# Attention with a paged cache, then three LoRA layers: the output weights are loaded earlier, into the cached keys' place

## The chip, the cores and the metric

One core of one Trainium2 chip. The metric is the device time of one execution in microseconds (us). The engines are PE (TensorE), DVE (VectorE), ACT (ScalarE), POOL (GpSimd) and SP (SyncE, which here only issues transfers). All transfers run on the core's 16 DMA engines.

## The reference

64 sequences of 32 tokens, width 512. Cut to what matters:

```
# layer 0: attention with a paged cache; D=128, 32 query heads, 8 key heads, 64 pages of 32 keys
q, k, v = x @ Wq.T, x @ Wk.T, x @ Wv.T            # then rmsnorm and rope on q and k
k_all = concat([k_cache[block_table], k])         # 16 pages (512 keys) and 32 new ones
v_all = concat([v_cache[block_table], v])
p = softmax(mask(q @ k_all.T * SCALE))            # cached keys at or beyond the length are masked
x = x + (p @ v_all).reshape(b, s, 32 * 128) @ Wo.T
# layers 1 to 3: low-rank adapters chosen per sequence, two of them with a base product
x = x + x @ W1.T + b1 + (x @ A1[id1].T) @ B1[id1].T
x = x + (x @ B2[id2].T) @ A2[id2].T
x = x + x @ W3.T + b3 + 2 * (x @ A3[id3]) @ B3[id3]
```

Everything is in fp32. Big products are split: a value is rounded to a high part, the rest is its low part, and three matmuls (high by high, low by high, high by low) stand for one.

## The kernel before

The program is three blocks, one after the other, each with one instruction stream per engine and a barrier between blocks.

`project` makes v, k and q. The weights come in 512-column chunks (1 MB each, two buffers), x is kept whole in SBUF as high and low parts (it arrives in 8 pieces through `xstage`; `x_lo_ready` counts the split pieces). A unit is one chunk by one tile of 128 tokens: 12 matmuls into one of 8 PSUM banks. The 32 units of v come first: ACT copies the bank into one of the two slots of `vout`, SP stores the slot to a scratch tensor in memory (256 KB, 128 rows of 2 KB). ACT's copy of unit n waits for the store of unit n-2, and PE's unit g waits for the copy of unit g-8. In between ACT and DVE split the next chunk's weights, a quarter each at the units 3, 6, 9 and 12 of a chunk (`split_next`). The key and query units follow, with their norm and rotation. POOL has nothing to do until the first of these needs its `rinv`.

`attend` goes over 64 sequences of 8 units (a key head with its 4 query heads). Per sequence SP loads the queries, the new keys and 16 cached pages into `kqraw`; from the ninth sequence on the pages come from `kcache`, a copy of the whole key cache in SBUF (64 KB a partition), which is loaded in 8 parts of 1 MB during the first eight sequences. POOL gathers the values, four indirect transfers of 128 rows of 4 KB. ACT and DVE split keys and queries, PE makes scores (`score`), DVE masks, ACT exponentiates, PE turns the probabilities (`turn_probs`) and multiplies them by the values (`weigh`). ACT copies half a sequence's result into `oT` (`group_out`), and SP stores it (`store`); a copy waits for the store of the sequence before. `sequence(b)` issues the loads for b+1 and then stores b-1.

`finish` goes over 16 tiles of 128 tokens. A tile is 8 chunks of 4 heads. Per chunk the attention output is loaded (`o_raw`), split by ACT (`split_high`) and DVE (`split_low`), and multiplied by the output weights, 12 matmuls (`project_chunk`). The three adapter layers of the tile before are spread between the chunks (`chain`). In tile 0 the 32 pieces of the output weights are loaded as well, each 256 KB into one of five `stage` slots, then ACT rounds it into `woh` and DVE writes the rest into `wol`; PE's matmuls of a head in tile 0 wait for that piece (`w_lo_ready`). The two base weights follow in the same way, 4 pieces each, split in tile 1. SP's order is written out by hand: the stage loads of a chunk, then the load of the output chunk two ahead.

Of the kernel before, what the change touches and what calls it, by code (L numbers as in the profile page):

```python
# [18 lines left out]
F32 = mybir.dt.float32  # L19
# [62 lines left out]
                      base=0, pattern=[[-1, P]], channel_multiplier=1).then_inc(ready, 1)  # L82


def project(nc, ps, a, scratch):

    with ExitStack() as ctx:
        def sb(name, shape, dt=F32):
# [81 lines left out]
        @block.sync  # L170
        def _(sp):
            def load_w(chunk, par):

                wait(sp, w_lo_ready, KT * (chunk - 1))
                sp.dma_start(wraw[:, par, :, :], a["w_all"][chunk] if isinstance(chunk, int)
                             else a["w_all"][bass.ds(chunk, 1), :, :, :].rearrange("a p k n -> p (a k) n"))\
                  .then_inc(w_loaded[par], 16)

            def load_first_w():
                for kt in range(KT):  # L180
                    sp.dma_start(wraw[:, 0, kt, :], a["w_all"][0][:, kt, :]).then_inc(first_w_loaded[kt], 16)

            for piece in range(X_PIECES):
                wait(sp, x_lo_ready, piece - X_STAGES + 1)
                sp.dma_start(xstage[:, piece % X_STAGES, :, :], a["xT"][:, piece, :, :])\
                  .then_inc(x_loaded[piece % X_STAGES], 16)
                if piece == 0:
                    load_first_w()
            load_w(1, 1)

            def store(pair, j, kind):

                r = TILES * (pair - 1) + j
                t, c = 2 * j % TILES, (2 * j % PAIR) // TILES
                head = c * HPC if kind == "k" else (2 * (pair - 2) + 2 * j // TILES) * HPC
                if not isinstance(head, int):
                    head = sp.snap(head)
                wait(sp, turned, r + 1)
                for half in range(2):
                    seqs = slice(BPT * (t + half), BPT * (t + half + 1))  # L200
                    dst = scratch[kind][seqs, :, bass.ds(head, HPC), :]
                    sp.dma_start(dst.rearrange("b (c k) h s -> (b c) k (h s)", k=DB),
                                 rot_out[:, j % 2, :, HPC * half:HPC * half + HPC, :].rearrange("p k h s -> p k (h s)"))\
                      .then_inc(stored[j % 2], 16)

            def body(pair, kind):
                for n in range(PAIR):
                    t, c = n % TILES, n // TILES
                    if t == 0 and kind * 2 + c >= 1:
                        chunk = 2 * pair + c + 1  # L210
                        if not isinstance(pair, int):
                            chunk = sp.snap(chunk)
                        load_w(chunk, (c + 1) % 2)
                    if kind == 0:
                        wait(sp, v_copied, n + 1)
                        sp.dma_start(scratch["v"][P * t:P * t + P, CH * c:CH * c + CH], vout[:, n % 2, :])\
                          .then_inc(v_stored[n % 2], 16)
                    m = n // 2 - TURN_LAG
                    if n % 2 == 1 and rot_kind(kind, 2 * m):
                        store(pair, m, rot_kind(kind, 2 * m))  # L220

            over_pairs(sp, body)
            for m in range(-TURN_LAG, 0):
                store(PAIRS, m, "q")
            for par in range(2):
                sp.wait_ge(v_stored[par], 16 * V_UNITS // 2)
                sp.wait_ge(stored[par], 16 * N_DUO)
            sp.wait_ge(w_loaded[0], 16 * PAIRS)

        @block.gpsimd  # L230
        def _(pool):
            pool.dma_start(pos_i[:, :], a["seqlen_by_tile"]).then_inc(consts_loaded, 16)
            pool.dma_start(row_in_seq[:, :], a["row_in_seq"]).then_inc(consts_loaded, 16)
            pool.dma_start(inv_freq[:, :], a["inv_freq"]).then_inc(consts_loaded, 16)
            pool.dma_start(norm_w[:, 0, :], a["k_norm"]).then_inc(consts_loaded, 16)
            pool.dma_start(norm_w[:, 1, :], a["q_norm"]).then_inc(consts_loaded, 16)
            pool.memset(minus_half[:, :], -0.5).then_inc(exponent_ready, 1)
            pool.wait_ge(exponent_ready, 1)

            def invert_rms(pair, j):  # L240

                r, par = TILES * (pair - 1) + j, j % 2
                pool.wait_ge(mean_sq_ready, r + 1)
                wait(pool, rotated_ready, r - 1)
                wait(pool, normalized, r - 1)
                pool.tensor_tensor(rinv[:, par, :, :].rearrange("p u h -> p (u h)"), mean_sq[:, par, :],  # L246
                                   minus_half[:, :], ALU.pow).then_inc(rinv_ready, 1)

            def body(pair, kind):
                for j in range(PAIR // 2):  # L250
                    if kind > 0:
                        invert_rms(pair, j)

            over_pairs(pool, body)
# [231 lines left out]
            over_pairs(pe, body)  # L486


def attend(nc, ps, a, scratch):


    with ExitStack() as ctx:
# [21 lines left out]
            return 4 + (n + n // HALF_HEADS + new) % 2  # L514

        CACHE_PARTS = 8
        kcache = sb("kcache", [P, PAGES, HK, PSIZE])
        kqraw = sb("kqraw", [P, 2, BLOCKS, HK, PSIZE])
        kqhi = sb("kqhi", [P, RING, KEYS + P], F32R)
        kqlo = sb("kqlo", [P, RING, KEYS + P], F32R)  # L520
# [75 lines left out]
        def _(sp):  # L596
# [37 lines left out]
            def sequence(b, par, source, cache_part=None):  # L634

                if not is_number(b, 0, BATCH - 1):
                    load_keys(b + 1, 1 - par, par, source)
                if par == 1 and not is_number(b, BATCH - 1):
                    fetch_pages(b + 2)
                if not is_number(b, 0, BATCH - 2, BATCH - 1):  # L640
                    load_new_v(b + 2, par)
                if cache_part is not None:
                    pages = slice(PAGES // CACHE_PARTS * cache_part, PAGES // CACHE_PARTS * (cache_part + 1))
                    sp.dma_start(kcache[:, pages, :, :], a["k_cacheT"][:, pages, :, :]).then_inc(kcache_loaded, 16)
                if not is_number(b, 0):
                    store(b - 1)

# [9 lines left out]
            with sp.Fori(CACHE_PARTS // 2, BATCH // 2 - 1) as i:  # L657
                for par in range(2):
                    sequence(sp.snap(2 * i + par), par, kcache)
            sequence(BATCH - 2, 0, kcache)  # L660
            sequence(BATCH - 1, 1, kcache)
            store(BATCH - 1)
            for half in range(HALVES):
# [247 lines left out]
            over_units(pe, step, 4)  # L911


def finish(nc, ps, a, scratch, out):


    with ExitStack() as ctx:
# [10 lines left out]
        GATHERS = BPT + 1  # L928
        stage = sb("stage", [P, STAGES, HID])
        woh = sb("woh", [P, HQ, HID], F32R)  # L930
        wol = sb("wol", [P, HQ, HID], F32R)
        bwh = sb("bwh", [P, 2, KT, HID], F32R)
        bwl = sb("bwl", [P, 2, KT, HID], F32R)
        o_raw = sb("o_raw", [P, 2, BPT, QUARTER, SEQ])
# [56 lines left out]
        def piece(p, high):  # L991
            if p < HQ:
                return (woh if high else wol)[:, p, :]
            return (bwh if high else bwl)[:, (p - HQ) // KT, p % KT, :]

        def pieces_of(t, c):
            if is_number(t, 0):
                return range(QUARTER * c, QUARTER * (c + 1))
            return {0: range(HQ, HQ + KT), 2: range(HQ + KT, PIECES)}.get(c, ()) if is_number(t, 1) else ()

        def loads_of(t, c):
            if is_number(t, 0):
                return range(QUARTER * c, QUARTER * (c + 1) if c + 1 < CHUNKS else HQ + KT)
            return range(HQ + KT, PIECES) if is_number(t, 1) and c == 1 else ()


# [29 lines left out]
        def _(sp):  # L1036
# [3 lines left out]
            def tile(t, par):  # L1040
                for c in range(CHUNKS):
                    for p in loads_of(t, c):
                        wait(sp, w_lo_ready, p - STAGES + 1)
                        src = a["woT"][:, p, :] if p < HQ else a["baseT"][:, (p - HQ) // KT, p % KT, :]
                        sp.dma_start(stage[:, p % STAGES, :], src).then_inc(stage_loaded[p % STAGES], 16)
                    if not (is_number(t, TILES - 1) and c + 2 >= CHUNKS):
                        sp.wait_ge(o_lo_ready, CHUNKS * t + c + 1)
                        ahead = (t, c + 2) if c + 2 < CHUNKS else (t + 1, c + 2 - CHUNKS)
# [54 lines left out]
        def _(act):  # L1103
# [22 lines left out]
            def tile(t, par):  # L1126
                for c in range(CHUNKS):
                    for p in pieces_of(t, c):
                        act.wait_ge(stage_loaded[p % STAGES], 16 * (p // STAGES + 1))
                        act.copy(piece(p, True), stage[:, p % STAGES, :]).then_inc(w_hi_ready, 1)  # L1130
                    if c + 1 < CHUNKS:
                        split_high(t, c + 1)
                    elif not is_number(t, TILES - 1):
# [10 lines left out]
        def _(dve):  # L1144
# [49 lines left out]
            def tile(t, par):  # L1194
                for c in range(CHUNKS):
                    for p in pieces_of(t, c):
                        dve.wait_ge(w_hi_ready, p + 1)
                        dve.tensor_tensor(piece(p, False), stage[:, p % STAGES, :],  # L1198
                                          piece(p, True).bitcast(F32), ALU.subtract).then_inc(w_lo_ready, 1)
                    if is_number(t, 0) and c == 1:  # L1200
                        set_up()
                    if c + 1 < CHUNKS:
# [88 lines left out]
def build(nc, a, out):  # L1291
# [3 lines left out]
        "q": nc.dram_tensor("q_scratch", (BATCH, D, HQ, SEQ), F32, kind="Internal").ap(),  # L1295
        "o": nc.dram_tensor("o_scratch", (BATCH, D, HQ, SEQ), F32, kind="Internal").ap(),
    }
    with nc.psum_tensor("banks", [P, 8, 512], F32) as ps:
        project(nc, ps, a, scratch)
        attend(nc, ps, a, scratch)  # L1300
        finish(nc, ps, a, scratch, out)


def lay_out(x, itok_Bx16_0_63, itok_B_207_1644, itok_B_6_15, itok_B_3_7, itok_B_0_23, L0_cond_Wq, L0_cond_Wk,
# [69 lines left out]
```

## Time and profile before

| | |
|---|---|
| median of 3 runs | 2526.46 us (2523.2 to 2530.99) |
| the profiled execution | 2528.0 us, span of its instructions 2526.2 us, mean granted clock of PE 0.985 |
| `project` | 0 to about 625 us |
| `attend` | about 630 to 1926 us |
| `finish` | 1929 to 2526 us |
| busy share of the span | PE 92%, DVE 69%, ACT 65%, POOL 40% |
| memory read, written | 290.94 MB, 88.08 MB |

Times in rows are us from the span's start, unless marked ns. In a row of the timeline the first number is the start, the second the duration, and the bracket is the idle time of the engine before it with what ended it. PEld is PE's weight load. q0 is the DMA queue that POOL fills, q1 the one that SP fills.

### The profile page before, as it was taken

The page shows a single profiled execution, that of the slowest core. Times are in us where ns is not written, and L with a number is a line of the kernel's source. Part 1 is how long each engine was busy: PE and PEld are TensorE (multiplying, and loading weights), DVE is VectorE, ACT ScalarE, POOL GpSimd, SP SyncE. Part 2 cuts the span into 40 slices and gives each one's busy share as a digit, 9 for nine tenths or more (in the row PEclk, how much of TensorE's full clock was granted, in tenths as well). Part 3 has the DMA queues.
Part 4 walks back from the last instruction along what each step waited for, and adds up shares of the span by engine and source line. Part 5 has one row for each costly group of instructions (what it writes and reads, how often), then busy time and mean ns, then how long its engine had stood idle before and what let it go on. Part 6 is the DMA issues. An engine that isn't in the chain of part 4 may idle for free. (4 is left out here: it accounts for less than half of the span.)

```text
span 2526.2 us, 54024 instructions
## 1 busy us (share of the span) xinstructions
PE 2327.1 (92%) x15264; PEld 2067.3 (82%) x15264; DVE 1739.2 (69%) x3873; ACT 1646.9 (65%) x4618; POOL 1004.7 (40%) x1080
## 2 busy tenths in 40 slices
PE   8998888884689999999999999999997999999998
PEld 7876667663589999999999999999996677777776
DVE  4377777777578888888898989989886422222222
ACT  4466666775578888888888888888886422222221
POOL 0122222222444444444444544544443444444443
PEclk9999999998799999999999999999998999999999
DMA  5233333332788878878788788878885533333331
GB/s 194 85 99 108 108 93 101 100 117 86 257 312 302 290 272 285 272 268 276 266 311 280 268 286 285 296 275 287 295 271 183 175 97 96 98 96 99 96 97 61
DMA packets 418699, 495.29 MB, mean 196 GB/s; under 512 B 35986, under 2 KB 339138, under 8 KB 416068
## 3 DMA queue, kind: packets, MB, share of 16 engines
q1 hardware_dynamic: 372868, 347.19, 42.1%
q0 software_dynamic: 45760, 147.31, 16.8%
q8 instruction: 25, 0.41, 0.1%
q14 instruction: 46, 0.38, 0.0%
HBM read 290.94 MB, written 88.08 MB: 150 GB/s over the span
## 5 line engine op out<-in xcount | busy, mean ns | idle before, releaser
L881 PE MATMUL banks<-a_probsT,a_v 128*128 128x128 f32 x4096 | 545.3, 276 | 37.3 <-DMA a_v<-in_v_rows,a_vrow_now 32.4
L881 PEld LDWEIGHTS banks<-a_probsT,a_v 128*128 128x128 f32 x4096 | 498.8, 192 | 45.2 <-issue 44.3
L783 DVE TENSOR_TENSOR a_kqlo<-a_kqraw,a_kqhi 128x672 fp32r<-128x672 f32 x512 | 436.4, 853 | 38.5 <-ACT a_kqhi L721 38.3
L793 DVE CUSTOM_DVE_ANT_0 a_scores<-banks,a_mask 128x544 f32<-128x544 f32 x512 | 367.8, 718 | 126.3 <-PE banks L842 103.1
L737 ACT COPY a_probsT<-banks 128x512 f32<-128x512 f32 x512 | 301.2, 588 | 151.8 <-PE banks L856 150.6
L721 ACT CAST a_kqhi<-a_kqraw 128x672 fp32r<-128x672 f32 x512 | 381.8, 746 | 23.4 <-DMA a_kqraw<-in_k_cacheT 23.4
L730 ACT ACTIVATE a_probs<-a_scores,a_nmax 128x544 f32<-128x544 f32 x512 | 387.4, 757 | 6.1 <-DVE a_nmax L793 3.3
L840 PE MATMUL banks<-a_kqhi 128*128 128x272 f32 x1024 | 339.5, 332 | 51.8 <-DVE a_kqlo L783 51.8
L481 PE MATMUL banks<-p_wh,p_xh 128*128 128x512 f32 x768 | 306.4, 399 | 62.8 <-DVE p_by_sin L411 55.3
L246 POOL TENSOR_TENSOR p_rinv<-p_mean_sq,p_minus_half 128x8 f32<-128x8 f32 x80 | 137.4, 1717 | 473.9 <-DVE p_rotated L420 366.1
L856 PE MATMUL banks<-a_ident,a_probs 128*128 128x128 f32 x2048 | 308.7, 273 | 15.4 <-ACT a_probsT L737 14.8
L703 POOL DMA_INDIRECT a_v<-in_v_rows,a_vrow_now x256 | 274.3, 1071 | 114.7 <-issue 62.3
L1091 POOL DMA_INDIRECT f_down<-in_down,f_down_now x192 | 218.1, 1136 | 244.4 <-PE banks L1272 194.5
L481 PE MATMUL banks<-p_wh,p_xl 128*128 128x512 f32 x768 | 300.2, 391 | 0.0
L481 PE MATMUL banks<-p_wl,p_xh 128*128 128x512 f32 x768 | 299.8, 390 | 0.0
L842 PE MATMUL banks<-a_kqhi,a_kqlo 128*128 128x272 f32 x1024 | 297.1, 290 | 0.0
L841 PE MATMUL banks<-a_kqlo,a_kqhi 128*128 128x272 f32 x1024 | 296.2, 289 | 0.0
L298 ACT ACTIVATE banks<-banks,p_rinv 128x128 f32<-128x128 f32 x640 | 171.6, 357 | 150.8 <-POOL p_rinv L246 150.8
L807 DVE TENSOR_SCALAR a_probs<-a_probs,a_rsum 128x512 f32<-128x512 f32 x512 | 259.6, 507 | 0.0
L856 PEld LDWEIGHTS banks<-a_ident,a_probs 128*128 128x128 f32 x2048 | 243.4, 140 | 19.3 <-issue 18.2
L1230 PE MATMUL banks<-f_woh,f_oh 128*128 128x512 f32 x512 | 226.6, 443 | 23.2 <-DVE f_wol L1198 21.1
L481 PEld LDWEIGHTS banks<-p_wh,p_xh 128*128 128x128 f32 x768 | 144.4, 188 | 116.4 <-DVE p_by_sin L411 75.8
(120 smaller groups left out, 4438.9 us busy)
## 6 DMA issues: line engine op xcount, KB each, us to landing
a_kqraw<-a_kcache SPq DMA_DIRECT2D x880, 128.0 KB
q_scratch<-p_xstage SPq DMA_DIRECT2D x128, 256.0 KB, 2.8
a_kqraw<-q_scratch SPq DMA_DIRECT2D x64, 512.0 KB
o_scratch<-a_oT SPq DMA_DIRECT2D x128, 256.0 KB
f_o_raw<-o_scratch SPq DMA_DIRECT2D x128, 256.0 KB
a_kqraw<-in_k_cacheT SPq DMA_DIRECT2D x144, 128.0 KB
p_wraw<-in_w_all SPq DMA_DIRECT2D x12, 1024.0 KB, 5.6
v_scratch<-p_vout SPq DMA_DIRECT2D x32, 256.0 KB, 2.0
```

Of the source, the lines that this page charges most:

```text
L481: last = pe.matmul(ps[:, n % BANKS, :], x_part[:, t // X_TILES, kt, cols], w_part[:, c, kt, :], start=(kt == 0 and x_part is xh and w_part ...
L703: pool.indirect_dma_start(v[:, par, j, :], None, a["v_rows"], bass.IndirectOffsetOnAxis(ap=vrow_now[:, par, j:j + 1], axis=0))\
L721: act.copy(kqhi[:, n % RING, :].rearrange("d (j s) -> d j s", s=PSIZE), kqraw[:, par, :, n % HK, :])\
L730: act.activation(probs[:, n % SLOTS, :], scores[:, par, :], ACT.Exp, bias=nmax[:, par:par + 1], scale=-1.0, accum_out=sums[:, n % 4:n % 4 ...
L737: act.copy(probsT[:, par, :, :].rearrange("k j q -> k (j q)"), ps[:, turn_bank(n), :])\
L783: dve.tensor_tensor(kqlo[:, n % RING, :].rearrange("d (j s) -> d j s", s=PSIZE), kqraw[:, par, :, n % HK, :], kqhi[:, n % RING, :].bitcast ...
L793: dve.tensor_tensor_reduce(scores[:, par, :].rearrange("q (a k) -> q a k", a=2), ps[:, 2 * par:2 * par + 2, 0:HALF_KEYS], mask[:, (n // HK ...
L840: pe.matmul(out, kqhi[:, slot, q_cols], kqhi[:, slot, keys], start=True, stop=False)
L841: pe.matmul(out, kqhi[:, slot, q_cols], kqlo[:, slot, keys], start=False, stop=False)
L842: last = pe.matmul(out, kqlo[:, slot, q_cols], kqhi[:, slot, keys], start=False, stop=True)
L856: last = pe.transpose(ps[:, turn_bank(n), P * j:P * j + P], probs[:, n % SLOTS, P * j:P * j + P], ident[:, :])
L881: last = pe.matmul(ps[:, OUT_BANK + half, P * place:P * place + P], v[:, b_par, j, D * (n % HK):D * (n % HK) + D], probsT[:, par, j, :], s ...
```

## The change

Two internal tensors in memory are added, `k_pages` and `wo_copy`, each 128 rows of 64 KB, 8.4 MB. In `project` POOL waits until x is split and issues two copies from memory to memory: the key cache into `k_pages`, the output weights into `wo_copy`. The block ends only when both have landed. In `attend` the key cache in SBUF is now the tensor `resident`, which lives on into `finish`, and its eight parts are loaded from `k_pages`. After `sequence(62)` has been issued, SP waits until the keys of the last sequence have landed, and then issues eight loads of 1 MB (8 KB a partition) from `wo_copy` over `resident`, each with a semaphore of its own; `sequence(63)`'s store of sequence 62 comes after them. In `finish` ACT rounds a piece from its place in `resident` into `woh`, and DVE writes the rest over it (`wol` is `resident`). The five stage slots serve only the base weights, the first four of which are loaded ahead of the last chunk of tile 0.

```diff
+            pool.wait_ge(x_lo_ready, X_PIECES)
+            pool.dma_start(scratch["k_pages"], a["k_cacheT"]).then_inc(copied, 16)
+            pool.dma_start(scratch["wo"], a["woT"]).then_inc(copied, 16)
...
+            sp.wait_ge(copied, 32)
...
-        kcache = sb("kcache", [P, PAGES, HK, PSIZE])
+        kcache = resident[:, :].bitcast(F32).rearrange("p (g h s) -> p g h s", g=PAGES, h=HK)
...
-                    sp.dma_start(kcache[:, pages, :, :], a["k_cacheT"][:, pages, :, :]).then_inc(kcache_loaded, 16)
+                    sp.dma_start(kcache[:, pages, :, :], scratch["k_pages"][:, pages, :, :]).then_inc(kcache_loaded, 16)
...
             sequence(BATCH - 2, 0, kcache)
+            sp.wait_ge(kq_loaded[1], 16 * (NPP + 2) * BATCH // 2)
+            wo = resident[:, :].bitcast(F32).rearrange("p (c x) -> p c x", c=len(wo_loaded))
+            for c, loaded in enumerate(wo_loaded):
+                sp.dma_start(wo[:, c, :], scratch["wo"].rearrange("p (c h) n -> p c (h n)", c=len(wo_loaded))[:, c, :])\
+                  .then_inc(loaded, 16)
             sequence(BATCH - 1, 1, kcache)
...
-        wol = sb("wol", [P, HQ, HID], F32R)
+        wol = resident[:, :].rearrange("p (h n) -> p h n", h=HQ)
...
+        def raw(p):
+            return wol[:, p, :].bitcast(F32) if p < HQ else stage[:, (p - HQ) % STAGES, :]
...
-                return range(QUARTER * c, QUARTER * (c + 1) if c + 1 < CHUNKS else HQ + KT)
+                return range(HQ, HQ + KT) if c + 1 == CHUNKS else ()
...
-                        act.wait_ge(stage_loaded[p % STAGES], 16 * (p // STAGES + 1))
-                        act.copy(piece(p, True), stage[:, p % STAGES, :]).then_inc(w_hi_ready, 1)
+                        if p < HQ:
+                            act.wait_ge(wo_loaded[p // QUARTER], 16)
+                        else:
+                            act.wait_ge(stage_loaded[(p - HQ) % STAGES], 16 * ((p - HQ) // STAGES + 1))
+                        act.copy(piece(p, True), raw(p)).then_inc(w_hi_ready, 1)
...
-                        dve.tensor_tensor(piece(p, False), stage[:, p % STAGES, :],
-                                          piece(p, True).bitcast(F32), ALU.subtract).then_inc(w_lo_ready, 1)
+                        dve.tensor_tensor(piece(p, False), raw(p), piece(p, True).bitcast(F32), ALU.subtract).then_inc(w_lo_ready, 1)
```

## Rows read from the trace of the kernel before

**Rows 1.** Page: busy tenths of PE in 40 slices of the span.
```profile
PE   8998888884689999999999999999997999999998
```
**Rows 2.** Windows: stretch, length, busy time of each engine, PE's clock, DMA share, GB/s.
```profile
80.00:120.00 40.00, 40.00 (x179) 33.10 (x178) 8.91 (x13) 20.73 (x97) 4.96 (x3) 1.00 0.21 73
1700.00:1800.00 100.00, 98.63 (x853) 98.23 (x852) 90.81 (x255) 89.47 (x191) 48.47 (x60) 1.00 0.82 278
2000.00:2100.00 100.00, 100.00 (x467) 77.52 (x465) 27.64 (x48) 24.50 (x46) 48.98 (x51) 1.00 0.32 96
```
**Rows 3.** The chain that ended last: shares by line, and one piece of it.
```profile
by line: PE banks L1230 13.0%; PE banks L1266 3.7%; PE banks L1257 1.9%; PE banks L1272 1.6%; DMA f_stage<-in_woT 1.1%; PE banks L1247 0.8%; DVE f_wol L1198 0.3%; DMA f_o_raw<-o_scratch 0.2%; ACT f_woh L1130 0.1%; DVE f_x_now L1191 0.1%; is
...
2002.01 2.77 PE banks L1230 x12
```
**Rows 4.** Timeline of PE, end of attention and start of the last block.
```profile
1910.15 1.06 PE L881 MATMUL banks<-a_probsT,a_v 128*128 128x128 f32 x8
...
1937.20 0.77 PE L1230 MATMUL banks<-f_woh,f_oh 128*128 128x512 f32 x1 [11.63 <-DVE f_wol L1198]
...
1979.22 0.50 PE L1230 MATMUL banks<-f_woh,f_oh 128*128 128x512 f32 x1 [1.37 <-DVE f_ol L1162]
```
**Rows 5.** Timeline of DVE in tile 0 of the last block.
```profile
1932.29 0.69 DVE L1162 TENSOR_TENSOR f_ol<-f_o_raw,f_oh 128x512 fp32r<-128x512 f32 x1 [10.36 <-ACT f_oh L1108]
1936.36 2.00 DVE L1198 TENSOR_TENSOR f_wol<-f_stage,f_woh 128x512 fp32r<-128x512 f32 x3 [3.38 <-ACT f_woh L1130]
...
1942.47 0.69 DVE L1198 TENSOR_TENSOR f_wol<-f_stage,f_woh 128x512 fp32r<-128x512 f32 x1 [0.65 <-ACT f_woh L1130]
...
1945.94 0.68 DVE L1162 TENSOR_TENSOR f_ol<-f_o_raw,f_oh 128x512 fp32r<-128x512 f32 x1
...
1972.28 1.34 DVE L1198 TENSOR_TENSOR f_wol<-f_stage,f_woh 128x512 fp32r<-128x512 f32 x2 [0.39 <-ACT f_woh L1130]
```
**Rows 6.** Timeline of ACT, end of attention and start of the last block.
```profile
1921.96 0.59 ACT L751 COPY a_oT<-banks 128x512 f32<-128x512 f32 x1
...
1931.64 0.62 ACT L1108 CAST f_oh<-f_o_raw 128x512 fp32r<-128x512 f32 x1 [5.39 <-DMA f_o_raw<-o_scratch]
```
**Rows 7.** Timeline of SP's issues: six stores from sequence 61's first on.
```profile
1893.52 33.08 SPq L628 DMA_DIRECT2D o_scratch<-a_oT  x6
```
**Rows 8.** Timeline of POOL: the last sequence's first gather.
```profile
1898.27 1.02 POOL L703 DMA_INDIRECT a_v<-in_v_rows,a_vrow_now  x1 [0.82 <-POOL a_v L699]
```
**Rows 9.** DMA queues in 1868 to 1869: packets, MB, share of 16 engines' time.
```profile
q0 software_dynamic: 87, 0.34, 81.8%
q1 hardware_dynamic: 88, 0.08, 22.5%
```
**Rows 10.** DMA in 58 to 60, where chunk 2's weights (8 KB rows) arrive.
```profile
DMA packets 101, 0.83 MB, mean 414 GB/s; under 512 B 0, under 2 KB 0, under 8 KB 0
```
**Rows 11.** Page: issues of value stores, KB each, median us to landing.
```profile
v_scratch<-p_vout SPq DMA_DIRECT2D x32, 256.0 KB, 2.0
```
**Rows 12.** Windows: the value stage, and the idle seam before the last block.
```profile
40.00:45.00 5.00, 5.00 (x24) 4.14 (x23) 0.00 (x0) 0.91 (x2) 0.00 (x0) 1.00 0.27 105
...
1929.00:1932.00 3.00, 0.00 (x0) 0.00 (x0) 0.00 (x0) 0.36 (x1) 2.77 (x5) 0.50 0.64 187
```
**Rows 13.** Timeline of DVE: the last two pieces of x.
```profile
20.19 2.53 DVE L333 TENSOR_TENSOR p_xl<-p_xstage,p_xh 128x1024 fp32r<-128x1024 f32 x2 [1.55 <-ACT p_xh L269]
```
**Rows 14.** Timeline of ACT: value units 2 and 3, 4 and 5, then 8, 9 and 10.
```profile
24.13 1.15 ACT L310 COPY p_vout<-banks 128x512 f32<-128x512 f32 x2 [1.70 <-DMA v_scratch<-p_vout]
...
28.99 1.20 ACT L310 COPY p_vout<-banks 128x512 f32<-128x512 f32 x2 [3.20 <-DMA v_scratch<-p_vout]
...
34.44 0.59 ACT L310 COPY p_vout<-banks 128x512 f32<-128x512 f32 x1 [1.07 <-DMA v_scratch<-p_vout]
...
36.52 0.59 ACT L310 COPY p_vout<-banks 128x512 f32<-128x512 f32 x1 [1.49 <-PE banks L481]
...
39.24 0.59 ACT L310 COPY p_vout<-banks 128x512 f32<-128x512 f32 x1 [1.61 <-PE banks L481]
```

## What was predicted, before the result was known

> **What bounds the kernel now.** Start with the page's slices [rows 1]: TensorE (PE) is at nine tenths or near it in all but a few, which lie at the two seams. By stretches [rows 2] the three blocks differ. While the values are projected PE is busy without a gap; in attention it is 99% busy and the two vector engines 90%; in the last block PE is alone at 100%. So an edit counts where it opens or closes a gap of PE. The chain that ended last [rows 3] puts 1.1% of the span, some 27 us, on loads of the output weights. PE's own rows [rows 4] show the place: the first matmul of the last block comes at 1937.20 after 11.63 us of nothing, and short gaps follow until 1979.2.
>
> **What is removed: the staged load of the output weights.** Before, 32 pieces of 256 KB came through five stage slots and tile 0 went at their pace: VectorE's (DVE) first subtract of a piece at 1936.36, the last ending at 1973.6 with its pair [rows 5]. After, the weights lie in SBUF and only the split of the first attention output stands ahead. It comes as before: ScalarE's (ACT) cast at 1931.64 [rows 6], DVE's part ending at 1933.0 [rows 5]. From there DVE sets the pace: 32 subtracts 0.67 us apart (three in 2.00) are 21.4, seven further output splits at 0.67 are 4.7, and set-up (1943.16, where the row of 1942.47 ends, to 1945.94) is 2.8: sum 28.9, so the last piece is ready at 1961.9 and not 1973.6, 11.7 us earlier. ACT needs (32 + 7) x 0.62 = 24 us and hides. PE starts at half clock as now, but at full clock a chunk of 12 matmuls is 2.77 us [rows 3] against DVE's 4 x 0.67 + 0.67 = 3.35, so it waits for DVE soon. PE's 1.37 us at 1979.22 [rows 4], a wait for an output chunk whose load stood behind stage loads, shrinks to about 0.9, since tile 1 still splits four base pieces first. Gain: 11.7 + 0.5 = 12.2; bounds 10.5 (each DVE row at its full 0.69 and a microsecond of cold PE) and 13.1 (the whole wait goes).
>
> **What is added at the end of attention.** SP issues the eight 1 MB loads after the stores of sequence 61 (the first at 1893.52 [rows 7], the second some 2 us on) and once the last keys have landed, so from about 1896.3, with bytes from 1898.3. They put 8.4 MB on SP's queue. Two things are late by it.
> First, the gather of the last sequence's values, issued from 1898.27 on GpSimd's queue [rows 8], bytes from 1900.2. How two queues share is to be seen in one microsecond in which both had work [rows 9]: 87 packets against 88, yet 0.34 MB against 0.08 MB. The engines took packets in turn, not bytes, and a packet was one contiguous row (4 KB of values, 1 KB of keys). The new load has 8 KB rows, and rows of that size go as single packets too: 101 packets for 0.83 MB, at 414 GB/s [rows 10]. So the gather gets a third: 2.1 MB at 138 GB/s is 15.2 us, and with 1.3 us to land (a 256 KB store takes 2.0 in all [rows 11], 0.6 to 0.7 of it bytes) it is there at 1916.7. PE wants it at 1910.15 [rows 4]: 6.5 us late.
> Second, the two stores of sequence 62 stand behind the load, and ACT's next copy into their buffer, at 1921.96 [rows 6], waits for the first. 8.4 + 2.1 + 0.26 MB at 414 GB/s from 1898.3 end at 1924.3, landed 1925.6: 3.6 late. The two overlap, so I take 6.5. Lower bound 3.6 (the gather shares by bytes). Upper 8.8: PE's clock fell to half in the last seam's idle time [rows 12], and a unit (some 20 of the 853 matmuls in 100 us [rows 2], 2.3 us) costs as much again at half clock. Behind the waiting instructions stand the last group's matmuls, one store and the end of the block, all on the path. No other issue of SP is passed: the key loads, page tables and new values of the last sequence are out already.
> The end alone is 6.5 - 12.2 = -5.7.
>
> **What is added in the projection.** GpSimd waits for the last piece of x, ready at 22.7 [rows 13], and issues two copies from memory to memory, 8.4 MB each; their bytes start about 24.7. The DMA engines have room on average: 0.27 busy at 105 GB/s [rows 12]. But each of the copies' 128 rows is 64 KB contiguous on both sides. If a packet is a row here too, 64 KB packets on GpSimd's queue meet the 2 KB packets of the value stores on SP's. A value store has 128 rows, 8 on each of 16 engines, and each would wait for a 64 KB packet, of which an engine has 16 in all. While the copies run, just two value stores get through.
> Now the chain. ACT's copy of unit n waits for the store of unit n-2 (`vout` has two slots), and PE's unit g for ACT's copy of unit g-8 (eight banks). ACT has copied units 0 to 3 by 25.3 [rows 14]; stores 2 and 3 are the two that crawl, and store 3 lands when the copies end. PE gets to unit 12 and then waits for the copy of unit 5, hence for store 3. How long do the copies take? No row shows memory to memory. Lower bound: 16.8 MB at a load's 414 GB/s [rows 10], 41 us. Upper: every byte crosses the memory twice; at 414 GB/s in all, 33.6 MB take 81 us. I take 81, since a load reaches its rate with one crossing and keeps the engines 100% busy [rows 10]; nothing shows the memory carrying more.
> The Trainium skill, "DMA: Bandwidth & Descriptors", "Latency and other measured facts", has 207 GB/s per direction for copies between memory tensors whose rows lie 512 KiB apart. By it the copies would take 81 us as well; no run before this shows it.
> With 81: the copies and the two stores (1.3) end at 107.0, store 3 lands 1.3 later, ACT's copy takes 0.6, PE starts unit 13 at 108.9. Before, it started at 44.7 (unit 9 done at 36.52, then 2.72 apart [rows 14]): +64.2. Then ACT must copy units 6 to 12 before it casts the last quarter of chunk 1's weights: 7 x 1.36 (28.99 to 34.44 is four copies [rows 14]) and 0.62 + 0.69 give 119.7, where PE wants unit 16 at 117.1: +2.6, which also covers a cold restart of PE. Sum +66.8; with 41 us it is +26.8. PE is the bound of this stretch [rows 2], so nothing gives it back.
> Costed at nothing: the key cache's new source (same shape and rows, other tensor); GpSimd's two issues, as it is idle then; the wait for the copies at the block's end, long after them.
>
> **Sum.** +66.8 + 6.5 - 12.2 = +61.1 on the profiled execution's 2528.0: 2589. The median of the runs is 1.5 lower, so 2588.
>
> **Rivals.**
> Small packets: the copies go in packets no longer than any in the trace, 8 KB [rows 10]. Then a value store's 8 packets wait 8 x 0.32 us (8 KB at 414/16 GB/s) and land in 4.6 instead of 2.0 [rows 11]; with 0.95 for copy and issue the two slots turn over in 2.8 us a unit against 2.72. Eight banks hide that: 0 to 3 us. The result is the end alone, -5.7: 2522, as a median 2521. For it: no packet over 8 KB stands in the trace, and the taking in turn is seen up to 4 KB only. Against: packets followed the rows in both places [rows 9, 10]. From some 12 KB a packet up the stall outweighs the gain.
> The Trainium skill, the same page, "SWDGE vs HWDGE vs iDMA", has a packet of GpSimd's queue at preferably no more than 4096 B. By that rule this rival's time, 2521, comes out, and 8 KB packets, which were SP's, don't speak against it.
> Fast copies: 64 KB packets, but the copies run nearer a load's rate, 41 to 60 us. +26.8 to +46 - 5.7: 2548 to 2567.
> Small packets and a gather that is hidden: only the store's 3.6 counts, or nothing. -8.6 to -12.2: 2514 to 2518. Against it stands the packet count [rows 9].
> Slower still: copies below 205 GB/s, or chunk 2's weight load caught behind them as well: above 2602.
>
> **Numbers.** Forecast case 0.46 (its own range 2570 to 2602), fast copies 0.20, small packets 0.21, small packets with a hidden gather 0.08, slower still 0.05. 0.3% is 7.6 us, about what a measurement of this kernel tells from no change. Faster 0.08, same 0.21, slower 0.71. To leave no more than two in ten out, the range must reach into the small-packet case: 2519 to 2602.
>
> **What the profile after would show.** Value stores landing 20 us and more after their issue, ACT's `vout` copy waiting for them, PE idle from about 42 to 109 but for one unit, everything later shifted by some 67; the packets of GpSimd's queue there 64 KB long. PE's first value matmul of the last sequence waiting some 6 us on the gather. The first cast of `woh` right behind the first of `oh`, and tile 0 some 29 us long at DVE's pace. Wrong would be: PE without a gap up to 100 (small packets), gaps that end near 67 (fast copies), or a last block that waits on a weight load.

## The result, and the profile after

| | before | after |
|---|---|---|
| median | 2528.72 us (4 runs, 2523.2 to 2531.82) | 2566.11 us (4 runs, 2561.0 to 2568.21) |
| ratio, 95% interval | | 1.0147 [1.0122, 1.0173] |
| profiled execution | 2528.0 us, span 2526.2 | 2568.21 us, span 2566.4 |
| granted clock of PE, mean | 0.985 | 0.973 |

The change makes the kernel 1.5% slower. The prediction had 2588, with 2570 to 2602 for its forecast case; the result lies below that, in its rival "fast copies" (2548 to 2567), and so still inside the whole range of 2519 to 2602.

The page after: PE by slices, against [rows 1].
```profile
PE   6798888888198999999999999999997999999998
```
The first two slices have fallen from 8 and 9 to 6 and 7: the loss is in the first 130 us. The windows of the value stage (columns as in [rows 2]) show PE idle for most of two stretches. Where the kernel before had PE busy without a gap at clock 1.00 [rows 2], here it restarts each time at 0.50, which is 1.2 GHz, after nearly idle stretches.
```profile
42.00:56.00 14.00, 1.20 (x6) 0.66 (x4) 0.00 (x0) 0.08 (x1) 0.00 (x0) 0.70 0.94 309
57.00:61.00 4.00, 4.00 (x10) 3.09 (x10) 0.00 (x0) 0.00 (x0) 0.00 (x0) 0.50 1.32 439
61.00:79.00 18.00, 0.81 (x3) 0.32 (x1) 0.00 (x0) 0.52 (x1) 0.00 (x0) 0.59 0.79 262
79.00:83.00 4.00, 3.88 (x9) 3.11 (x10) 0.69 (x1) 2.31 (x5) 0.00 (x0) 0.50 0.43 166
```
ACT's timeline there, which answers to [rows 14]: the third store (its release is the copy at 55.92) and the fourth (78.48) are the two that crawl.
```profile
24.27 1.23 ACT L314 COPY p_vout<-banks 128x512 f32<-128x512 f32 x2 [1.67 <-DMA v_scratch<-p_vout]
25.38 0.62 ACT L269 CAST p_wh<-p_wraw 128x512 fp32r<-128x512 f32 x1
55.92 0.59 ACT L314 COPY p_vout<-banks 128x512 f32<-128x512 f32 x1 [29.91 <-DMA v_scratch<-p_vout]
78.48 1.14 ACT L314 COPY p_vout<-banks 128x512 f32<-128x512 f32 x2 [21.98 <-DMA v_scratch<-p_vout]
...
88.08 0.62 ACT L269 CAST p_wh<-p_wraw 128x512 fp32r<-128x512 f32 x1
```
PE's timeline there: unit 12 waits for the one copy, unit 13 for the other. Unit 13 started at 44.5 before.
```profile
56.65 0.77 PE L485 MATMUL banks<-p_wh,p_xh 128*128 128x512 f32 x1 [13.45 <-ACT p_vout L314]
79.12 0.80 PE L485 MATMUL banks<-p_wh,p_xh 128*128 128x512 f32 x1 [17.31 <-ACT p_vout L314]
...
90.24 0.39 PE L485 MATMUL banks<-p_wh,p_xh 128*128 128x512 f32 x1
```
The last of these rows is the first matmul of unit 16. It has no bracket, and neither has any row between 79.12 and there: PE did not wait again. DVE had the last quarter of that unit's weights ready at 89.43:
```profile
88.74 0.69 DVE L332 TENSOR_TENSOR p_wl<-p_wraw,p_wh 128x512 fp32r<-128x512 f32 x1 [3.00 <-ACT p_wh L269]
```
The DMA view of 24 to 77, the time of the copies (packets, MB, share of 16 engines' time):
```profile
q0 software_dynamic: 279, 16.78, 95.7%
q1 hardware_dynamic: 374, 0.69, 3.4%
```
Two copies of 8.39 MB in rows of 64 KB are 256 packets, and there are only 279, some of them small. 16 x 53 us x 0.957 / 256 is 3.2 us for each, and 16.78 MB in 53 us is 317 GB/s, every byte read and written.

The end of attention, against [rows 4], [rows 6] and [rows 8]: POOL issues the last gather at 1937.43, PE waits 7.88 us for it, then works at a clock of 0.54, and ACT's copy at 1972.02 waits for no store.
```profile
1937.43 1.39 POOL L712 DMA_INDIRECT a_v<-in_v_rows,a_vrow_now  x1 [0.82 <-POOL a_v L708]
```
```profile
1958.00 2.05 PE L890 MATMUL banks<-a_probsT,a_v 128*128 128x128 f32 x8 [7.88 <-DMA a_v<-in_v_rows,a_vrow_now]
```
```profile
1958.00:1963.00 5.00, 5.00 (x25) 5.00 (x26) 0.52 (x1) 0.06 (x1) 0.00 (x0) 0.54 1.01 423
```
```profile
1972.02 0.59 ACT L760 COPY a_oT<-banks 128x512 f32<-128x512 f32 x1
1975.71 0.59 ACT L760 COPY a_oT<-banks 128x512 f32<-128x512 f32 x1 [2.09 <-PE banks L902]
1981.94 0.62 ACT L1122 CAST f_oh<-f_o_raw 128x512 fp32r<-128x512 f32 x1 [5.64 <-DMA f_o_raw<-o_scratch]
1982.47 2.17 ACT L1147 CAST f_woh<-resident 128x512 fp32r<-128x512 f32 x4
```
The last block, against [rows 5]: DVE never waits for a weight, its subtracts come in fours of 2.48 us, and its first pause is the 0.83 us at 2011.08.
```profile
2007.16 2.48 DVE L1215 TENSOR_TENSOR resident<-resident,f_woh 128x512 fp32r<-128x512 f32 x4
...
2011.08 0.69 DVE L1227 TENSOR_TENSOR f_x_now<-f_x_in,banks 128x512 f32<-128x512 f32 x1 [0.83 <-PE banks L1246]
```
A new row stands beside it. POOL's copy of 64 x 3 numbers takes 18.65 us and ends at 2010.29, just as that pause begins (2010.25).
```profile
1991.64 18.65 POOL L1096 COPY f_up_now<-f_up_row 64x3 int32<-64x3 int32 x1 [8.88 <-DVE f_down_row L1172]
```
Before the change DVE paused for each weight, and the same copy took 1.18 us:
```profile
1946.08 1.18 POOL L1082 COPY f_up_now<-f_up_row 64x3 int32<-64x3 int32 x1 [12.95 <-DVE f_down_row L1155]
```
The adapters' gathers stand behind it, and PE pays for it at the first adapter:
```profile
2021.00 1.94 PE L1273 MATMUL banks<-f_xT,f_downT 128*64 128x128 f32 x8 [3.16 <-ACT f_xT L1136]
```

**Where the time went.** Four marks cut every run of this study into stages: the first squared unit (start of keys' projection), POOL's first issue of the last gather, ACT's last copy of attention's output, and the end of the span. All numbers are us; the ratio is against runs of the kernel before beside it.

| kernel | first squared unit | from it to the last gather | to the last output copy | to the end | median, ratio |
|---|---|---|---|---|---|
| before | 99.1 | 1799.2 | 27.4 | 600.5 | 2528.7 |
| after | 136.7 | 1800.8 | 38.3 | 590.7 | 2566.1, 1.0147 |
| copies alone | 135.7 | 1787.0 | 28.0 | 601.2 | 2559.7, 1.0135 [1.0113, 1.0157] |
| 4 KB packets | 119.1 | 1791.2 | 38.0 | 592.0 | 2546.9, 1.0078 [1.0057, 1.0099] |
| one copy big | 134.2 | 1805.2 | 38.4 | 590.8 | 2560.9, 1.0122 [1.0093, 1.0151] |
| keys' copy alone | 114.7 | 1792.0 | 28.3 | 601.8 | 2536.4, 1.0048 [1.0027, 1.0070] |
| 4 KB, weights in 2 KB | 120.0 | 1803.2 | 36.6 | 589.5 | 2547.9, 1.0069 [1.0043, 1.0095] |
| 4 KB, weights by POOL | 121.4 | 1803.0 | 27.9 | 593.0 | 2544.5, 1.0066 [1.0042, 1.0089] |
| 4 KB, DVE waits | 119.9 | 1798.0 | 37.7 | 587.8 | 2543.6, 1.0066 [1.0042, 1.0091] |
| copies spread | 99.8 | 1793.1 | 37.1 | 591.8 | 2526.1, 0.9989 [0.9973, 1.0006] |
| all three mends | 100.7 | 1795.5 | 28.1 | 592.1 | 2517.8, 0.9962 [0.9944, 0.9981] |
| the same, 2 KB | 100.8 | 1796.6 | 28.1 | 593.0 | 2518.4, 0.9963 [0.9946, 0.9980] |

Of the 40.2 us between the two spans 37.6 arose in the projection, 1.6 in the stage after it, 10.9 at the end of attention, and the last block gave 9.8 back. The second stage, most of it attention, lies anywhere between 1787 and 1805 in these twelve traces, also where the code of it is the same. So effects of a few us are read by stage, not from the totals.

### The profile page after: what moved, and what is told of

The parts are those of the page before. It is cut to its first block and busy times, and to the rows that moved or that the text cites. A ratio compares the mean times of both kernels' runs of the same rounds, so it can differ in the third digit from the quotient of the medians.

```text
span 2566.4 us, 54003 instructions
## 1 busy us (share of the span) xinstructions
PE 2342.9 (91%) x15264; PEld 2085.1 (81%) x15264; DVE 1737.3 (68%) x3873; ACT 1646.3 (64%) x4618; POOL 1009.7 (39%) x1082
## 5 line engine op out<-in xcount | busy, mean ns | idle before, releaser
L792 DVE TENSOR_TENSOR a_kqlo<-a_kqraw,a_kqhi 128x672 fp32r<-128x672 f32 x512 | 438.4, 856 | 41.8 <-ACT a_kqhi L730 41.8
L849 PEld LDWEIGHTS banks<-a_kqhi 128*128 128x128 f32 x1024 | 197.1, 192 | 52.6 <-issue 51.3
```

The lines of the kernel that those rows point to most:

```text
L792: dve.tensor_tensor(kqlo[:, n % RING, :].rearrange("d (j s) -> d j s", s=PSIZE), kqraw[:, par, :, n % HK, :], kqhi[:, n % RING, :].bitcast ...
L849: pe.matmul(out, kqhi[:, slot, q_cols], kqhi[:, slot, keys], start=True, stop=False)
```

## The experiments

**The copies alone**, in the kernel before; nobody reads them:
```
+ pool.wait_ge(x_lo_ready, X_PIECES)
+ pool.dma_start(scratch["k_pages"], a["k_cacheT"]).then_inc(copied, 16)
+ pool.dma_start(scratch["wo"], a["woT"]).then_inc(copied, 16)
```


> The kernel before, with the two copies added to the projection and nothing else; nobody reads them. My theory (the whole loss is made by the copies' 64 KB packets in the projection): the first squared unit some 37.6 us late as in the trace after, and the run at 2528.7 + 37.6 = 2566, the same as the changed kernel, since its end and its last block together give about nothing (10.2 lost, 9.9 won). Rival (the end of attention is what costs, the projection catches up): under 2545.

The first squared unit came 36.6 us late, and the run took 2559.7, under the 2566 of the theory and far above the 2545 of the rival. The interval of its ratio overlaps that of the whole change: the copies carry the loss.

**Both copies in 4 KB packets**, in the changed kernel:
```
- pool.dma_start(scratch["k_pages"], a["k_cacheT"])
+ pool.dma_start(scratch["k_pages"], a["k_cacheT"], max_dma_last_dim=4096)
(the weights' copy alike)
```


> The changed kernel with both copies cut into packets of 4 KB. Theory (value stores wait for one packet of the copy for each of their own): a store waits 8 x 4 KB in place of 8 x 64 KB an engine, so it lands in 4 us, the banks hide it, and TensorE has no gap from 42 to 95; the run loses the 37.6 us and comes to 2529, 0 to 3 us about the kernel before. Rival (the copies cost by the memory's rate, whatever their packets): at least 2550, with TensorE still waiting for some 20 us.

Neither was right, though the rival was nearer. 20.0 us were lost in the projection, not 0 to 3, and the run took 2546.9. Packets do matter, since as many bytes cost 17.6 us less. ACT's timeline shows what the 4 KB packets still do:
```profile
34.66 0.59 ACT L314 COPY p_vout<-banks 128x512 f32<-128x512 f32 x1 [9.13 <-DMA v_scratch<-p_vout]
...
43.66 0.59 ACT L314 COPY p_vout<-banks 128x512 f32<-128x512 f32 x1 [6.28 <-DMA v_scratch<-p_vout]
...
52.26 0.59 ACT L314 COPY p_vout<-banks 128x512 f32<-128x512 f32 x1 [5.43 <-DMA v_scratch<-p_vout]
...
69.21 0.59 ACT L314 COPY p_vout<-banks 128x512 f32<-128x512 f32 x1 [4.69 <-DMA v_scratch<-p_vout]
69.69 0.62 ACT L269 CAST p_wh<-p_wraw 128x512 fp32r<-128x512 f32 x1
```
A pair of units takes some 9 us where PE needs 5.4. The DMA view of the same kernel shows part of the reason, first in 42 to 43, then the store issued in 44 to 45, then 45 to 47:
```profile
q0 software_dynamic: 44, 0.18, 71.6%
q1 hardware_dynamic: 47, 0.09, 30.9%
...
v_scratch<-p_vout SPq DMA_DIRECT2D x1, 256.0 KB, 7.9
...
q0 software_dynamic: 178, 0.73, 103.4%
q1 hardware_dynamic: 2, 0.00, 0.1%
v_scratch<-p_vout SPq DMA_DIRECT2D x1, 256.0 KB, 8.3
```
With work in both queues they take turns, 44 packets against 47. But the store whose data ACT had ready at 44.25 shows hardly a packet before 47, and it took 7.9 us to land; the next one, issued at the end of 45 to 47, took 8.3. Two stores also stand in one queue, so their turns add up: 16 packets an engine, not 8. Nor do eight banks hide eight units. PE's one long wait in this run is for weights:
```profile
71.09 0.80 PE L485 MATMUL banks<-p_wh,p_xh 128*128 128x512 f32 x1 [17.20 <-DVE p_wl L332]
```
It is unit 16, at 52.6 before. The last quarter of its weights is cast at 69.69, behind ACT's copy of unit 12. ACT works in order, so PE can be only four units ahead there. 71.1 - 52.6 = 18.5, and the restart at half clock makes it 20: unit 17 comes at 75.4, where it came at 55.4 before.

**Only the weights' copy in 4 KB packets**, the keys' copy ahead of it in 64 KB:

> The changed kernel with the keys' copy as it is (64 KB packets) and only the weights' copy behind it in 4 KB packets. Theory (taking packets in turn): eight rounds of big packets last until about 50, the third value store (8 packets an engine) lands then and the fourth some 3 us on, TensorE takes up unit 13 at about 54.5 in place of 44.7, and 10 to 13 us are lost, so 2539 to 2542. Rival (the stall is half of the bytes' time, so it goes by halves): 19 us lost, 2548.

Both missed: 35.1 us lost in the projection. PE waited 11.56 us for unit 12, then again for weights:
```profile
54.68 0.76 PE L485 MATMUL banks<-p_wh,p_xh 128*128 128x512 f32 x1 [11.56 <-ACT p_vout L314]
...
84.82 0.79 PE L485 MATMUL banks<-p_wh,p_xh 128*128 128x512 f32 x1 [14.93 <-DVE p_wl L332]
```
My expectation had left out that the tail of 4 KB packets goes on slowing every pair of stores once the banks have no slack left. This is a reason until it is tried without the tail:

**The keys' copy alone**, 64 KB packets, nothing behind it, in the kernel before:

> The kernel before, with the keys' copy alone (8.4 MB, 64 KB packets) added and nothing else. The run with one big copy lost 35 us where I had expected 10 to 13; the reason may be its tail of 4 KB packets. Theory, made sharper: what holds TensorE is its unit 16, whose weights ScalarE casts behind its copy of unit 12; in the copies-only trace that cast is at 87.7 and TensorE 36.6 us late, 9 us after the fourth store lands. With eight rounds of big packets and nothing behind them the fourth store lands at 53 to 54, so unit 16 starts 12 to 14 us late: first squared unit at 111 to 113, total 2540 to 2542. Rival (the stall goes by the bytes, whatever comes behind): half of 36.6, 117.4 and 2546. If the tail was not the reason: 35 again.

15.6 us, against the theory's 12 to 14 and the rival's 18.3; 35 is excluded, so the tail was the reason. PE's only wait is for unit 12:
```profile
54.78 0.76 PE L484 MATMUL banks<-p_wh,p_xh 128*128 128x512 f32 x1 [11.88 <-ACT p_vout L313]
```
Unit 12 came at 41.8 before, so this is 13.0; the other 2.6 is the restart, which windows show at a clock of 0.50 from 54 to 58 and 0.74 from 58 to 62. The expectation had left it out, and the wait that it had named, unit 16 for its weights, did not occur. The median, 2536.4, is under the 2540 it had.

**The weight loads in 2 KB packets** (from here on in the kernel with 4 KB copies):

> The run with 4 KB copies, and in it the eight weight loads cut into packets of 2 KB (they were 8 KB). Read from the issue of the last gather to the last copy of attention's output: 27.4 us before the change, 38.3 after it, 38.0 with 4 KB copies. Theory (the queues take packets in turn, so a gather's 4 KB packet waits for one packet of the weights): the gather gets two thirds of the engines in place of one, its bytes take 8 us in place of 15, TensorE waits 0 to 1 us for it, and what is left is the store behind the loads: 30 to 32 us. Rival (the gather is late by the sum of the bytes, or the loads' issue): 38 again. Total 6 to 7 under the run with 4 KB copies, 2540.

The gather's wait of 8.9 us with 4 KB copies is gone, as turns by packets would have it, but the stage is still 36.6 us, where 30 to 32 were expected: a new wait has come. (PE also reached its first value product 15.0 us after the gather's issue, where it was 11.9 before, without waiting for the gather; why is open.) SP's timeline:
```profile
1924.44 18.20 SPq L668 DMA_DIRECT2D resident<-wo_copy  x8
1942.69 18.01 SPq L632 DMA_DIRECT2D o_scratch<-a_oT  x4
```
SP was held for 18.20 us by eight issues that took it 3.98 in the trace after, and the store behind them went out late. ACT's timeline:
```profile
1954.90 0.59 ACT L761 COPY a_oT<-banks 128x512 f32<-128x512 f32 x1 [4.79 <-DMA o_scratch<-a_oT]
```

**The weight loads by POOL behind the last gather**:
```
- sp.dma_start(wo[:, c, :], ...)                         # ahead of the last sequence's stores
+ pool.dma_start(wo[:, c, :], ..., max_dma_last_dim=4096)  # after the loop of gathers
```


> The run with 4 KB copies, and in it the eight weight loads issued by GpSimd on its own queue behind the last gather, in 4 KB packets. Theory: the gather has the engines for itself, the stores meet the loads only packet by packet, so issue of the last gather to the last copy of attention's output goes back to 27.4 to 28.5 us, and the last block starts at most 2 us later after that copy because its first loads share with the rest of the weights. 8 to 10 us under the run with 4 KB copies, 2538. Rival (the cold clock and the wait come from something else at the end of attention): 38 again.

27.9 us, where the kernel before had 27.4: the 10.9 of this stage, cold clock included, come from the loads running with the gather. The start of the last block is 3.6 us later (last output copy 1952.26, first cast of it 1962.04, 9.8 us on, where it was 6.2), more than the 2 expected. The last stores now meet the weights, which is the likely reason. From the last gather to the end it is 620.9 us in place of 630.0, 9.1 less, as the 8 to 10 had it; the medians show only 2.4 of it, and no run says where the rest went.

**DVE waits for POOL's two small copies**, once, at the end of its set-up:
```
  dve.wait_ge(own_ready, 16)
+ dve.wait_ge(row_now_ready, 2)
```


> The run with 4 KB copies, and in it VectorE waits at the end of its set-up until GpSimd's two small copies of adapter rows are done. Theory (GpSimd's copy of 64 x 3 numbers took 18.65 us in both traces, ending just when VectorE first paused in its row of subtracts, so the one keeps the other out): the copy takes 1 to 2 us, the adapters' gathers start some 17 us earlier, TensorE's wait of 3.1 us for the first adapter goes, and the last block is 4 to 5 us shorter than with 4 KB copies (592.0 us from the last copy of attention's output to the span's end). Rival (the copy's length is the profiler's and the gathers are late by VectorE's set-up itself): no change, 592.

As the theory had it: the last block took 587.8 us, 4.2 less. POOL's timeline:
```profile
1971.55 0.18 POOL L1096 COPY f_up_now<-f_up_row 64x3 int32<-64x3 int32 x1 [8.88 <-DVE f_down_row L1172]
```

**The copies in 32 parts**, one with each of POOL's calls while keys and first queries are projected:
```
+ def copy_part(pair, j):
+     to, source = ((scratch["k_pages"], a["k_cacheT"]), (scratch["wo"], a["woT"]))[pair - 1]
+     part = slice(to.shape[1] // (PAIR // 2) * j, to.shape[1] // (PAIR // 2) * (j + 1))
+     pool.dma_start(to[:, part], source[:, part]).then_inc(copied, 16)
```


> The changed kernel with the copies not in one go at the start but in 32 parts of 0.5 MB, one for each pair of units while keys and first queries are projected: rows of 4 KB, one part each 5.4 us. Theory (the loss is made by value stores behind a queue that is never empty, with the cast of the next weights behind them on ScalarE): a part is gone in under 2 us, no value store meets one, the first squared unit is at 99.1 as before and the projection loses 0 to 2 us; total 2528 + 2 = 2529 to 2531. Rival (16.8 MB of copies cost their time wherever they stand): 2545 or more.

99.8 at the first squared unit and 2526.1 in all, 0.9989 [0.9973, 1.0006]: 16.8 MB copied at no cost that shows. The parts of the keys landed 4.1 us after their issue in the median, not under 2, but the issues lie 5.7 us apart and more. The run changes two things at once, the size of a piece and the stage it stands in; which of them counts is not parted.

**All three mends together**, with the weights in 4 KB and in 2 KB packets:

> Three mends together in the changed kernel: copies in 32 parts (first squared unit at 99.8), weights on GpSimd's queue behind the last gather (27.9 us from its issue to attention's last output copy, where 37 to 38 stood), VectorE's wait for GpSimd's two small copies. Theory: the parts add. 0.7 later in the projection, 0.5 later at the end of attention, and a last block of 593.0 - 4.2 = 588.8 us in place of 600.5: 10.5 under the kernel before, 2517, a ratio of 0.996. Rival (parts trade off, since the weights still flow when the last block begins): a last block of 592 or more, 2521.

> The same three mends with the weights in 2 KB packets. With 4 KB packets on GpSimd's queue the last stores of attention landed some 3.5 us late. If that lateness is turns, each store packet waiting for one of the weights, half-size packets save up to half of it: 1 to 2 us under the run with 4 KB, the first cast of the attention output 8 us after the last output copy in place of 9.8. If it is the bytes, or GpSimd's pace of issuing smaller packets, no change or a few us more.

2517.8, 0.9962 [0.9944, 0.9981]: faster than both kernels. The total came as expected, the parts not quite: the last block took 592.1, the rival's figure. ACT's timeline shows the first cast 11.0 us after the last output copy:
```profile
1924.25 0.58 ACT L765 COPY a_oT<-banks 128x512 f32<-128x512 f32 x1 [2.09 <-PE banks L907]
1935.22 0.62 ACT L1127 CAST f_oh<-f_o_raw 128x512 fp32r<-128x512 f32 x1 [10.39 <-DMA f_o_raw<-o_scratch]
```
With 2 KB packets it is 11.2 and the time the same, so the lateness is not turns of single packets; bytes or POOL's issuing are left, and no run parts them.

## Why the prediction was right or wrong

**The result** fell outside the forecast case: the sum of 2588 was 22 us too high. Direction and place held, and most of the mechanism; three terms were mis-sized, one hold that I named did not bind, and one wait was missing.

**The step that failed** is "How long do the copies take?". I took 81 us and gave 41 as the lower bound; they took 53, at 317 GB/s counting each byte once. That "nothing shows the memory carrying more" than 414 GB/s, read and write together, was the error: it carried 634. Put into the same chain, 53 us (the two stores' bytes among them, so from 24.7 to 77.7, then 1.3 to land and 0.6 for ACT) starts unit 13 at 79.6 (measured 79.12), 34.9 late by the same reckoning instead of 64.2 (my 44.7 for the kernel before was ACT's copy of unit 12; PE itself took up unit 13 at 44.5); with the 2.6 of the cast behind units 6 to 12 that is 37.5, and 37.6 was measured. So +66.8 should have been +37.5. Packets of a whole row, two stores crawling and unit 13 waiting for the second of them held. The last link did not, and its size came out by luck. I had units 6 to 12 and the cast behind them as the hold of unit 16. PE came to it at 90.24 without a gap, 0.8 us after its weights were ready. What took the time was the cold restart, which I had only named beside the cast: units 13 to 15 took 11.1 us in place of 8.2, and with unit 13 itself 34.6 late (79.1 - 44.5) the 3.0 make 37.6.
Of the Trainium skill, "DMA: Bandwidth & Descriptors", "Latency and other measured facts", I had weighed 207 GB/s per direction. Copies with rows of 64 KB ran at 317 here, so the measurement decides against using it for them.

**The end stall**, +6.5 with an upper bound of 8.8, measured 10.9. The wait for the gather alone was 7.9 (6.5 forecast). The cold restart, which I kept for the bound only, added 2.2: the last sequence's first two value products began 4.7 us apart, where it was 2.5 before. The other 0.7 or so had arisen before PE waited. The 3.6 of the store did not show, as it overlaps.

**The finish gain**, -12.2, measured -9.8, and that hides two errors. Tile 0 did better: DVE's subtracts ran 0.60 us apart in rows of four, not 0.67, and its last subtract of tile 0 ended at 2009.64, 33.9 us after attention's last output copy began, where I had 36.2. The other is a wait that I hadn't named: POOL's small copy, shut out for 18.65 us by the very density of DVE's work that I had forecast; without it 4.2 us more are gained. The two together would make 12.2 + 2.3 - 4.2 = 10.3.
The Trainium skill, "SBUF — State Buffer", "SBUF: two separate sides", has a port pair that DVE with two operands from SBUF and GpSimd lock against each other for whole instructions. The rows agree that the two keep each other out: 18.65 us beside back-to-back subtracts of two SBUF operands, 0.18 when DVE stood still. By it a wait could have been foreseen, but a short one; that it lasted through the whole row of DVE's instructions, and not through one of them, is what the trace adds.

**The rivals.** "Small packets" was priced at -5.7 in all; 4 KB packets measured +19.7. "Eight banks hide that" was wrong by the cast behind the copies, and a store's landing, put at 4.6 us with 8 KB packets, was about 8 with 4 KB. The packets did follow the rows, as [rows 9] and [rows 10] had suggested; the figure of the Trainium skill, "DMA: Bandwidth & Descriptors", "SWDGE vs HWDGE vs iDMA", of preferably no more than 4096 B for GpSimd's packets, which I had weighed for this rival, was not what the queue did with 64 KB rows.

**The sum made good.** 37.6 + 10.9 - 9.8 = 38.7, and 1.6 in the stage between, which I don't explain; traces of equal code differ by more.

## What to carry to other kernels

A background copy costs by what queues behind it, not by its bytes: 16.8 MB cost 37.6 us as one block of 64 KB packets in a stage that stores every 2.7 us, 20 us in 4 KB packets, and nothing that shows in 32 parts where the stage has slack. Count buffers of slack up to the next instruction on the same in-order engine (with 4 KB packets the weight cast, at four units), not up to the number of banks. When a stage is made dense on DVE, look for the small GpSimd operation that lived in its pauses.

## What the runs showed of the hardware

- A copy from memory to memory of 128 rows of 64 KB went in packets of 64 KB, 3.2 us each, at 317 GB/s of data (634 GB/s read and written). In 50 to 51 of the trace after, both queues had work. The DMA view:
```profile
q0 software_dynamic: 30, 0.98, 316.6%
q1 hardware_dynamic: 29, 0.06, 15.2%
```
30 packets against 29, for 0.98 MB against 0.06.
- A 4 KB-packet stream on one queue delays another queue's store beyond the turns themselves: of the 7.9 us of the store above some 2.7 passed with hardly a packet of it, and a whole store takes 2.0 where nothing is beside it. Why is open.
- Eight issues of 1 MB held SP for 4.0 us with 8 KB rows and for 18.2 us when cut into 2 KB.
- PE restarts at clock 0.50 after each long wait here; it cost 3.0 us in the trace after (unit 13 on), 1.6 us with 4 KB packets and 2.6 us with the keys' copy alone, beyond the wait itself.
